# Down projection in full float32 without splitting its inputs, and the routing multiplication done by POOL

**Profiler page.** The page is one execution under the profiler, slowest core; times in us unless marked ns, Lnnn a source line. Parts: engine busy times, 40 slices in busy tenths (PEclk is TensorE's granted clock), DMA queues, the critical chain, the costliest instruction groups (busy, mean ns, idle before and its releaser), DMA issues. The chain is left out here.

```text
span 799.5 us, 12399 instructions
## 1 busy us (share of the span) xinstructions
PE 610.8 (76%) x4120; PEld 329.8 (41%) x4120; DVE 646.8 (81%) x1265; ACT 358.6 (45%) x676; POOL 376.8 (47%) x388
## 2 busy tenths in 40 slices
PE   0057758699968868998868788998899998557873
PEld 0023323244434434554434444554445554345642
DVE  6975898966799899878799999877767778677774
ACT  2044434333334544554245454563264654425771
POOL 4023445332355745755265664563265755433441
PEclk9999999999999999999999999999999999755555
DMA  4025624220632303012522312003322230123100
GB/s 135 0 98 154 185 70 127 80 67 3 185 87 72 100 15 92 16 34 62 171 74 60 94 30 78 28 22 91 102 88 89 80 105 9 44 83 94 36 15 14
DMA packets 45663, 59.75 MB, mean 75 GB/s; under 512 B 6368, under 2 KB 29408, under 8 KB 45600
## 3 DMA queue, kind: packets, MB, share of 16 engines
q1 hardware_dynamic: 45600, 58.96, 24.4%
HBM read 52.38 MB, written 6.55 MB: 74 GB/s over the span
## 5 line engine op out<-in xcount | busy, mean ns | idle before, releaser
L527 POOL TENSOR_TENSOR h_lo<-hb,h_hi 128x512 f16<-128x512 f32 x100 | 119.9, 1199 | 191.7 <-ACT h_hi L619 191.5
L559 POOL TENSOR_TENSOR pr_lo<-pr,pr_hi 128x512 f16<-128x512 f32 x112 | 135.1, 1216 | 23.3 <-ACT pr_hi L671 23.2
L619 ACT ACTIVATE h_hi<-hb 128x512 f16<-128x512 f32 x100 | 62.6, 626 | 151.7 <-DVE hb L772 138.8
L1022 PE MATMUL up_ps<-xT_hi,w_hi 128*128 128x512 f16 x200 | 78.7, 393 | 32.4 <-DVE hb L772 29.9
L666 ACT ACTIVATE pr<-score_ps 128x512 f32<-128x512 f32 x128 | 75.8, 592 | 54.7 <-PE score_ps L1099 30.4
L758 DVE SCALAR_TENSOR_TENSOR th<-th,gate_ps 128x512 f32<-128x512 f32 x100 | 68.2, 682 | 37.1 <-ACT th L614 36.5
L1022 PE MATMUL gate_ps<-xT_hi,w_hi 128*128 128x512 f16 x200 | 78.3, 392 | 23.4 <-DVE th L758 23.4
L671 ACT ACTIVATE pr_hi<-pr 128x512 f16<-128x512 f32 x128 | 80.7, 630 | 4.1
L1035 PE MATMUL y_ps<-h_hi,w_hi 128*128 128x512 f16 x200 | 77.5, 387 | 6.5 <-DVE res L787 6.5
L823 DVE TENSOR_REDUCE mx<-score_ps 128x2 f32<-128x512 f32 x96 | 65.7, 688 | 15.8 <-PE score_ps L1084 15.3
L1022 PE MATMUL gate_ps<-xT_lo,w_hi 128*128 128x512 f16 x200 | 78.3, 392 | 0.0
(11 more groups left out here) (179 smaller groups left out, 1329.8 us busy)
## 6 DMA issues: line engine op xcount, KB each, us to landing
arena<-experts SPq DMA_DIRECT2D x25, 384.0 KB, 4.0
cb<-c_scratch SPq DMA_DIRECT2D x32, 256.0 KB, 3.5
arena<-ctx_heads SPq DMA_DIRECT2D x16, 384.0 KB, 4.1
qz<-q_scratch SPq DMA_DIRECT2D x84, 64.0 KB, 2.3
cb<-c_scratch SPq DMA_DIRECT2D x16, 224.0 KB, 2.9
cb<-c_scratch SPq DMA_DIRECT2D x16, 192.0 KB, 2.8
cb<-c_scratch SPq DMA_DIRECT2D x16, 160.0 KB, 2.7
res<-x SPq DMA_DIRECT2D x4, 512.0 KB, 5.3
```

What stands on the lines that cost most here:

```text
L527: nc.gpsimd.tensor_tensor(h_lo[t % (LAG + 1)][:, :], hb[t % 2][:, :], h_hi[t % (LAG + 1)][:, :], ALU.subtract).then_inc(h_lo_ready, 1)
L559: nc.gpsimd.tensor_tensor(pr_lo[(8 * m + e) % 3][:, :], pr[e % 2][:, :], pr_hi[e % 4][:, :], ALU.subtract).then_inc(pr_lo_ready, 1)
L1022: ins = nc.tensor.matmul(bank_ap, wt[:, j, gu, k, :], xt[i][:, k, :], start=(k == 0 and wt is w13_hi and xt is xT_hi), stop=last)
```

**Timings so far.**

- median of 3 runs: 801.22 us
- the profiled execution, its span: 799.5 us
- PE (TensorE matmul) busy: 610.8 us, 76%
- DVE (VectorE) busy: 646.8 us, 81%
- ACT (ScalarE) busy: 358.6 us, 45%
- POOL (GpSimd) busy: 376.8 us, 47%

**Task.**

```python
def _swiglu(x, w13_, w2_):
    gu = x @ w13_.T
    g, u = jnp.split(gu, 2, axis=-1)
    return jax.nn.silu(g) * u @ w2_.T
...
scores = jax.nn.softmax(x @ gate_w.T, axis=-1)
topk_w, topk_ids = lax.top_k(scores, TOP_K)
topk_w = topk_w / (topk_w.sum(-1, keepdims=True) + 1e-20)
combine = jnp.einsum('tk,tke->te', topk_w, jax.nn.one_hot(topk_ids, E, dtype=topk_w.dtype))
...
    y = _swiglu(x, w13_e, w2_e)
    return (acc + c_e[:, None] * y, None)
out, _ = lax.scan(body, jnp.zeros_like(x), (w13, w2, combine.T))
out = out + _swiglu(x, sw13, sw2)
...
x = x + _L0_xattn_ref(16, 128, 256, L0_xattn_w, L0_xattn_u, _layernorm(x, axis=-1), ctx_2048)
x = x + _L0_ffn_ref(_layernorm(x, axis=-1), L0_ffn_gate_w, L0_ffn_w13, L0_ffn_w2, L0_ffn_sw13, L0_ffn_sw2)
x = x + _L1_xattn_ref(_layernorm(x, axis=-1), ctx_2048, ctx_2048)
x = x + _L1_ffn_ref(_layernorm(x, axis=-1), L1_ffn_weight, L1_ffn_scale)
```

**Patch.** The down projection's weights are loaded straight into a float32 tile and kept unscaled; the hidden tile hb stays float32, in three buffers. One float32 matmul for each half of the output features takes the place of three float16 ones. ScalarE's and GpSimd's splits of the weights and of hb go, and so does VectorE's scaling of the weights. The multiplication of a routed tile with its routing weights moves from VectorE (second slot of a tile) to GpSimd (first slot), and VectorE's product with up moves from the second slot to the third. The tile th has two buffers.

```diff
-ROUTE_SCALE = H_SCALE * 0.5 / (W_SCALE * W_SCALE)
+ROUTE_SCALE = 0.5 / (W_SCALE * W_SCALE)
...
-        w2_hi = sb("w2_hi", [P, TILES, FEAT], F16)
-        w2_lo = sb("w2_lo", [P, TILES, FEAT], F16)
+        w2 = sb("w2", [P, TILES, FEAT])
...
-        th = sb("th", [P, TOK])
-        hb = [sb(f"hb{i}", [P, TOK]) for i in range(2)]
+        th = [sb(f"th{i}", [P, TOK]) for i in range(2)]
+        hb = [sb(f"hb{i}", [P, TOK]) for i in range(LAG + 1)]
...
-                    sp.dma_start(stage[j % 3], experts[j]).then_inc(stage_in[j % 3], 16)
+                    sp.dma_start(stage[j % 3], experts[j, :, 0:2 * FEAT]).then_inc(stage_in[j % 3], 16)
+                    sp.dma_start(w2[:, j, :], experts[j, :, 2 * FEAT:3 * FEAT]).then_inc(w2_in[j % 3], 16)
...
@@ gpsimd
-                if r == 2 and 0 <= t < TILES * BLOCKS:
-                    pool.wait_ge(h_hi_ready, t + 1)
-                    nc.gpsimd.tensor_tensor(h_lo[t % (LAG + 1)][:, :], hb[t % 2][:, :], h_hi[t % (LAG + 1)][:, :],
-                                            ALU.subtract).then_inc(h_lo_ready, 1)
-            def weights(slot):
...
-                    nc.gpsimd.tensor_tensor(w2_lo[:, j, :], stage[j % 3][:, 2 * FEAT:3 * FEAT], w2_hi[:, j, :],
-                                            ALU.subtract).then_inc(w2_lo_ready, 1)
+                if r == 0 and 0 <= t < TILES * BLOCKS and t % TILES >= OPEN:
+                    c = ROUTED * (t // TILES) + t % TILES - OPEN
+                    pool.wait_ge(gate_used, t + 1)
+                    pool.wait_ge(route_in[c % 3], parts_in[c])
+                    nc.gpsimd.tensor_tensor(th[t % 2][:, :], th[t % 2][:, :], cb[c % 3][:, :], ALU.mult).then_inc(route_used, 1)
...
@@ scalar
-                        if t >= 1:
-                            act.wait_ge(h_ready, t)
-                        nc.scalar.activation(th[:, :], gate_ps[:, :], ACT.Tanh, scale=0.5 / W_SCALE).then_inc(tanh_ready, 1)
-                    if r == 2:
-                        act.wait_ge(h_ready, t + 1)
-                        if t > LAG:
-                            act.wait_ge(y_done, t - LAG)
-                        nc.scalar.activation(h_hi[t % (LAG + 1)][:, :], hb[t % 2][:, :], ACT.Copy).then_inc(h_hi_ready, 1)
+                        if t >= 2:
+                            act.wait_ge(h_ready, t - 1)
+                        nc.scalar.activation(th[t % 2][:, :], gate_ps[:, :], ACT.Tanh, scale=0.5 / W_SCALE).then_inc(tanh_ready, 1)
...
-                    act.wait_ge(w13_lo_ready, j + 1)
-                    nc.scalar.activation(w2_hi[:, j, :], stage[j % 3][:, 2 * FEAT:3 * FEAT], ACT.Copy).then_inc(w2_hi_ready, 1)
...
@@ vector
-                    if r == 1:
+                    if r == 2:
                         j = t % TILES
-                        dve.wait_ge(gate_used, t + 1)
                         if j >= OPEN:
-                            c = ROUTED * (t // TILES) + j - OPEN
-                            dve.wait_ge(route_in[c % 3], parts_in[c])
-                            nc.vector.tensor_tensor(th[:, :], th[:, :], cb[c % 3][:, :], ALU.mult).then_inc(route_used, 1)
-                            dve.wait_ge(route_used, c + 1)
+                            dve.wait_ge(route_used, ROUTED * (t // TILES) + j - OPEN + 1)
+                        else:
+                            dve.wait_ge(gate_used, t + 1)
                         dve.wait_ge(up_ready, t + 1)
-                        if t >= 2:
-                            dve.wait_ge(h_lo_ready, t - 1)
+                        if t > LAG:
+                            dve.wait_ge(y_done, t - LAG)
                         if j >= OPEN:
-                            nc.vector.tensor_tensor(hb[t % 2][:, :], th[:, :], up_ps[:, :], ALU.mult).then_inc(h_ready, 1)
+                            nc.vector.tensor_tensor(hb[t % (LAG + 1)][:, :], th[t % 2][:, :], up_ps[:, :], ALU.mult).then_inc(h_ready, 1)
...
-                    part = stage[j % 3][:, 2 * FEAT:3 * FEAT]
-                    nc.vector.tensor_scalar(part, part, W_SCALE, None, ALU.mult)
...
@@ tensor
-                pe.wait_ge(h_lo_ready, t + 1)
+                pe.wait_ge(h_ready, t + 1)
                 if n == 0:
-                    pe.wait_ge(w2_lo_ready, j + 1)
+                    pe.wait_ge(w2_in[j % 3], 16 * (j // 3 + 1))
                 elif j == 0:
                     pe.wait_ge(y_added, n)
                 for c in range(HALF):
-                    cols = slice(c * P, (c + 1) * P)
-                    nc.tensor.matmul(y_ps[c][:, :], w2_hi[:, j, cols], h_hi[t % (LAG + 1)][:, :], start=(j == 0), stop=False)
-                    nc.tensor.matmul(y_ps[c][:, :], w2_lo[:, j, cols], h_hi[t % (LAG + 1)][:, :], start=False, stop=False)
-                    ins = nc.tensor.matmul(y_ps[c][:, :], w2_hi[:, j, cols], h_lo[t % (LAG + 1)][:, :], start=False,
+                    ins = nc.tensor.matmul(y_ps[c][:, :], w2[:, j, c * P:(c + 1) * P], hb[t % (LAG + 1)][:, :], start=(j == 0),
                                            stop=(j == TILES - 1))
```

More of the change, by code:

```diff
@@ L37 @@
 W_SCALE = 64.0
-H_SCALE = 8.0
-ROUTE_SCALE = H_SCALE * 0.5 / (W_SCALE * W_SCALE)
+ROUTE_SCALE = 0.5 / (W_SCALE * W_SCALE)
 SLOTS = 3 * TILES
@@ L212, in build @@
         arena = sb("arena", [P, 10 * FEAT])
-        stage = [arena[:, 3 * FEAT * i:3 * FEAT * (i + 1)] for i in range(3)]
+        stage = [arena[:, 2 * FEAT * i:2 * FEAT * (i + 1)] for i in range(3)]
         ysb = arena[:, 0:HALF * TOK].rearrange("p (h t) -> p h t", h=HALF)
@@ L254, in build @@
         xT_lo = [sb(f"xT_lo{i}", [P, HALF, TOK], F16) for i in range(2)]
-        th = sb("th", [P, TOK])
-        hb = [sb(f"hb{i}", [P, TOK]) for i in range(2)]
-        others = [t[:, :].rearrange("p (b t) -> p b t", b=BB) for t in (*cb, *hb)]
+        th = [sb(f"th{i}", [P, TOK]) for i in range(2)]
+        hb = [sb(f"hb{i}", [P, TOK]) for i in range(LAG + 1)]
+        others = [t[:, :].rearrange("p (b t) -> p b t", b=BB) for t in (*cb, *hb[0:2])]
         def wkv_buffers(n, h):
@@ L262, in wkv_buffers @@
             return tuple(t[:, :, :] for t in (top, num_s, den_s, keep, take, now, take_v, now_v))
-        h_hi = [sb(f"h_hi{i}", [P, TOK], F16) for i in range(LAG + 1)]
-        h_lo = [sb(f"h_lo{i}", [P, TOK], F16) for i in range(LAG + 1)]
         stats3 = sb("stats3", [P, 6])
@@ L330, in build @@
         w13_lo_ready = sem("w13_lo_ready")
-        w2_hi_ready = sem("w2_hi_ready")
-        w2_lo_ready = sem("w2_lo_ready")
+        w2_in = [sem(f"w2_in{i}") for i in range(3)]
         gate_ready = sem("gate_ready")
@@ L348, in build @@
         h_ready = sem("h_ready")
-        h_hi_ready = sem("h_hi_ready")
-        h_lo_ready = sem("h_lo_ready")
         y_done = sem("y_done")
@@ L444, in weights @@
                         sp.wait_ge(w13_lo_ready, j - 2)
-                        sp.wait_ge(w2_lo_ready, j - 2)
                         sp.wait_ge(stage_in[j % 3], 16 * (j // 3))
-                    sp.dma_start(stage[j % 3], experts[j]).then_inc(stage_in[j % 3], 16)
+                        sp.wait_ge(w2_in[j % 3], 16 * (j // 3))
+                    sp.dma_start(stage[j % 3], experts[j, :, 0:2 * FEAT]).then_inc(stage_in[j % 3], 16)
+                    sp.dma_start(w2[:, j, :], experts[j, :, 2 * FEAT:3 * FEAT]).then_inc(w2_in[j % 3], 16)
             def attention(m, a):
@@ L459, in attention @@
                     else:
-                        sp.wait_ge(w2_lo_ready, TILES)
+                        sp.wait_ge(w13_lo_ready, TILES)
                         for s in range(3):
@@ L602, in _ @@
                     moe(slot)
-                weights(slot)
         @block.scalar
@@ L625, in moe @@
                     for c in range(HALF):
-                        nc.scalar.activation(ysb[:, c, :], y_ps[c][:, :], ACT.Copy,
-                                             scale=1.0 / (H_SCALE * W_SCALE)).then_inc(y_copied, 1)
+                        nc.scalar.activation(ysb[:, c, :], y_ps[c][:, :], ACT.Copy).then_inc(y_copied, 1)
             def weights(slot):
@@ L633, in weights @@
                     nc.scalar.activation(w13_hi[:, j, :, :, :].rearrange("p a b c -> p (a b c)"),
-                                         stage[j % 3][:, 0:2 * FEAT], ACT.Copy, scale=W_SCALE).then_inc(w13_hi_ready, 1)
-                    act.wait_ge(w13_lo_ready, j + 1)
-                    nc.scalar.activation(w2_hi[:, j, :], stage[j % 3][:, 2 * FEAT:3 * FEAT], ACT.Copy).then_inc(w2_hi_ready, 1)
+                                         stage[j % 3], ACT.Copy, scale=W_SCALE).then_inc(w13_hi_ready, 1)
             def attention(m, a):
@@ L757, in moe @@
                         dve.wait_ge(tanh_ready, t + 1)
-                        nc.vector.scalar_tensor_tensor(th[:, :], th[:, :], 1.0, gate_ps[:, :], ALU.add,
+                        nc.vector.scalar_tensor_tensor(th[t % 2][:, :], th[t % 2][:, :], 1.0, gate_ps[:, :], ALU.add,
                                                        ALU.mult).then_inc(gate_used, 1)
```

(25 more changed lines are left out.)

**Estimate beforehand.** Between 65 and 686 us no engine was taken as the limit alone, VectorE leading early and TensorE from 460 to 610 us. Stage terms -11 - 6 + 5 + 2 = -10 us gave 791 us, range 770 to 818.

**Effect.** New time over old: 1.0156, so slower.

The changed kernel takes 813.9 us (median of 4 runs, 813.44 to 814.68) against 800.81 us (4 runs): 1.0156 times as long, 95% interval 1.0136 to 1.0176. It is slower by 13 us where 10 us less had been forecast. The profiled execution spans 812.1 us.

The account below looks back on a forecast made before the run.

Parts of the forecast that it names:

- TensorE's added time: Down projection on TensorE: 1.29 us a tile becomes 1.72 us with full-float32 matmuls, +43 us over 100 tiles.
- the time from 460 us on: Last two stages: +5 us from 460 to 610 us, with TensorE at 93%, and +2 us from 610 to 686 us.
- the forecast's stages: Stretches of the kernel's time: up to 160 us, 160 to 460, 460 to 610 and 610 to 686 us.
- the first two terms: Up to 160 us, -11 us; from 160 to 460 us, about -6 us.
- Up to 160 us: VectorE leads clearly; its 7.8 us scaling and some ten multiplications of 0.77 us go, counted as -11 us.
- From 160 to 460 us: TensorE gets about 21 us more but has 51 us idle, VectorE 37 us less; at about 92% TensorE, about -6 us.
- VectorE's relief in this stretch: From 160 to 460 us VectorE was to get 37 us less work.
- The other outcome that the forecast held possible: TensorE's idle time stays through fixed order, later product and GpSimd; two thirds of 43 us show: about 818 us; slower, chance 0.31.
- GpSimd for the multiplication: GpSimd trades a subtraction for a multiplication of the same size; not the limit, so nothing was counted there.

**Why the prediction was wrong.**

**The main cause.** The kernel got slower because VectorE's product with up, which frees the PSUM bank of up for TensorE's next tile, now stands behind the third slot's attention and recurrence instructions in VectorE's fixed order. Moving that product alone back to the second slot, with everything else as changed, gave 784.1 us instead of 813.9. Leaving it in the third slot but ahead of that slot's other instructions gave 782.9. TensorE's waits for it were 52.9 us in the changed kernel and 15.3 and 14.0 us in these two. Two instruction lists meet badly there: TensorE issues up, then the down projection, then the slot's scores; VectorE reads those scores, does what else the slot holds and then takes the product. So the bank of up comes free only after all that, and little but gate is left for TensorE to do before the next up: in one tile that was followed in both kernels the product came 3.5 us after up in the changed kernel and 1.5 us after it where it was taken first. What the wait for scores and what VectorE's other work in the slot contribute was not separated.

**How the change adds up.** By the ratios to the kernel before: float32 down projection alone 0.9668 (-27 us); the multiplication moved to GpSimd besides, in the second slot, 0.9763 (+0.95%, about +8 us); the product put behind the third slot's instructions, 1.0156 (+3.9%, about +31 us). The steps lead from one kernel to the next, so they add up to the measured +13 us, but their sizes hold for this order only: with the product in the third slot, behind the other instructions, the multiplication on GpSimd was a gain of about 19 us (1.0398 with both products on VectorE, 1.0156 in the changed kernel).

**TensorE's added time: the term was right, its effect was not.** The forecast had 0.86 us for each full-float32 matmul and 43 us in all, and the trace has that: each is two records that start 0.43 us apart. The Trainium skill, page "FP8 and Floating Point Precision", section "TensorE Precision Notes", says that true float32 takes four passes through the array; the trace agrees, 0.86 us being four times the 0.215 us of a float16 matmul. But with the order left alone these 43 us came with a kernel 27 us faster, and TensorE was busy 144.4 of 150 us in its fullest stretch, 96%. The forecast had the time from 460 us on lose 7 us to it.

**Where the 23 us of the miss lie.** The ends of the blocks, at 200, 371, 547 and 688 us before, are not quite the forecast's stages, but close enough: the first block gained 3.2 us where about 11 had been forecast, the second lost 7.5 where 6 had been forecast as a gain, the last two lost 9.2 where 7 had been forecast as a loss. Nearly all of it is in the first two terms.

**Up to 160 us: -11 us was forecast, the trace gives less.** The first block's output was ready 3.2 us earlier, though VectorE's busy time up to 160 us fell by 10.9 us: TensorE's wait for hb stayed nearly as it was, 14.7 us before and 13.6 after. With the product in the second slot there was more to gain: with the float32 down projection alone the same point came at 187.4 us instead of 200.5.

**From 160 to 460 us: here the sum failed.** It took VectorE's freed time to become TensorE's time, at 92% of TensorE. TensorE stood at 85 and 89%. In this stretch its waits for the score banks and for gate did shrink (17.9 and 10.6 us before; 3.0 and 1.4 after), and another ate most of that: the wait for hb rose from 11.6 to 29.1 us. The step that failed is that the sum counted only durations and put nothing for the move of the product from the second slot to the third. TensorE's idle time, which was to take up the added work, went in part into the longer waits for hb. With the product back in the second slot TensorE was busy 90% of this stretch and 97% of the next, near or above what had been taken. VectorE's relief in this stretch was also counted somewhat too high, as 37 us: the trace of the kernel before has 41 routing multiplications there, 32.1 us in all. The other outcome that the forecast held possible, 818 us, had that in it: it named the fixed order, the later slot and GpSimd together, and the result is 4 us from it. That its number came so near is in part luck, since its own mechanism was half wrong: it wanted two thirds of TensorE's 43 us to show. With TensorE's work put back to its old size the changed order still took 796.9 us, only 17 us less, while the order alone is worth 30.

**GpSimd for the multiplication: counted only as relief for VectorE.** With the product in the second slot it cost about 8 us. VectorE waits 48.1 us there for GpSimd's result, of 1337 ns where VectorE needed 771 ns itself, and of the 66.9 us of multiplications that VectorE lost, 24 came back as longer times of its other instructions. Which of the two makes the 8 us was not separated. The forecast held that nothing need be counted since GpSimd is not the limit; the product can only come when the multiplication is done, wherever it is done.

**Gains that the forecast didn't count.** It left out what the removed splits did to VectorE. With the float32 down projection alone GpSimd's busy time fell from 376.8 to 239.6 us and VectorE's by 43 us, of which the removed scaling explains 7.8. The scan of the denominators went from 950 to 629 ns with the same operands. With the multiplication moved to GpSimd, and nothing else changed, it was back at 839 ns, and in the changed kernel, whose GpSimd is busy 352.7 us, it took 1017 ns. So the changed kernel had no such gain: its VectorE has 75.2 us less to do, and 75.7 had been taken away. The Trainium skill, page "SBUF — State Buffer", section "SBUF: two separate sides", says that VectorE instructions with two SBUF inputs and GpSimd instructions that read SBUF exclude each other on a shared port pair; the scan has two SBUF inputs, and 629 ns without GpSimd's multiplications against 839 ns with them fits that. That the port is the cause was not shown, since the two kernels also overlap their work differently. How the 27 us divide between that, the freed ScalarE, the added buffers of th and hb and the shorter way from hb to the down projection stays open: it was not tried.

**What to carry to other kernels.**

Where engines walk fixed lists, an instruction that frees a buffer is placed by what stands ahead of it on its own engine and by what those wait for, not by its slot's number; here one line, at the same work, was worth 30 us. Before forecasting such a move, write down the loop (matmul into the bank, instructions ahead of the reader, reader, next matmul into the bank) and see which other work got into it. Idle time is no price in itself: the faster kernel had VectorE waiting 48 us for GpSimd and TensorE 15 us for VectorE, the slower one 17 and 53.

**What the runs showed of the hardware.**

TensorE can be filled much further than the kernel before suggested: 144.4 of 150 us with the float32 down projection alone, at a granted clock of 1.00 of its upper level (2.4 GHz). Between 160 and 610 us the mean granted clock was 0.94 to 0.95 in the three stretches with both products on VectorE in the third slot (76 us of waits for hb), and 0.99, 0.99 and 1.00 with both in the second slot (17 us). The two don't always go together: with the product first in the third slot (14 us of waits) the clock was 0.98, 0.95 and 0.99. Time and clock do: of the ten executions with half of one down matmul left out, the three longest, over 803 us, had the lowest clocks, 0.889 to 0.890, against 0.896 to 0.905 in the others, below 798 us. How much of the price of the waits is paid in slower matmuls was not separated.

Splitting values to feed cheaper float16 matmuls can cost more than it saves: the six float16 matmuls of a tile take 1.29 us and the two of float32 1.72 us, yet the kernel with the latter, everything else in its old order, was 3.3% faster.
